# TensorE's warm-up products start from the first constant written, on other weights, and are 71 instead of 46

**Trace summary.** The page is one execution under the profiler, slowest core; times in us unless marked ns, Lnnn a source line. Parts: engine busy times, 40 slices in busy tenths (PEclk is TensorE's granted clock), DMA queues, the critical chain, the costliest instruction groups (busy, mean ns, idle before and its releaser), DMA issues.

```text
span 155.6 us, 2675 instructions
## 1 busy us (share of the span) xinstructions
PE 145.3 (93%) x865; PEld 104.8 (67%) x865; DVE 114.7 (74%) x412; ACT 58.8 (38%) x158; POOL 47.2 (30%) x67
## 2 busy tenths in 40 slices
PE   0998999999999999999999999999999999999692
PEld 0965657857665677588886888865666665688471
DVE  2548999788788649898987897436788778348974
ACT  3173692277432552627734853012444341100000
POOL 8400003429913000000000000777777777500000
PEclk9999999999999999999999999999999999999998
DMA  3999999999999999200010210245352312159983
GB/s 101 319 358 369 423 421 388 349 349 348 349 348 349 349 348 354 83 0 0 26 54 0 74 47 0 63 127 118 103 121 77 90 44 80 58 161 346 405 318 125
DMA packets 21904, 31.26 MB, mean 201 GB/s; under 512 B 2018, under 2 KB 17928, under 8 KB 21891
## 3 DMA queue, kind: packets, MB, share of 16 engines
q1 hardware_dynamic: 20498, 27.71, 52.0%
q0 software_dynamic: 1392, 3.39, 8.1%
HBM read 23.65 MB, written 8.13 MB: 204 GB/s over the span
## 4 chain that ended last, share of the span: by engine, by line
PE 42%; DVE 21%; DMA 16%; issue 7%; ACT 5%; SPq 5%; POOL 1%; POOLq 1%; DVEq 0%; ACTq 0%
PE bank L1184 14%; PE bank L1518 9%; DMA w_sb<-in_L_wmod_dram 6%; DMA w_sb<-results 6%; PE bank L1379 5%; DVE bmax L838 3%; PE bank L1540 3%; PE bank L1502 2%; DMA arena<-token_rows,gather_idx 2%; SPq L384 2%; ACT prob L541 2%; DMA results<-arena,res_idx 2%; PE bank L1452 1%; PE bank L1531 1%; DVE rows L859 1%
## 5 line engine op out<-in xcount | busy, mean ns | idle before, releaser
L448 POOL DMA_INDIRECT arena<-token_rows,gather_idx x16 | 16.3, 1016 | 51.4 <-DVE gather_idx L960 46.8
L1327 PE MATMUL bank<-arena 128*128 128x256 f32 x72 | 17.2, 382 | 0.4 <-issue 0.4
L1518 PE MATMUL bank<-w_sb,arena 128*64 128x256 f32 x128 | 17.0, 387 | 0.0
L1327 PEld LDWEIGHTS bank<-arena 128*128 128x128 f32 x72 | 13.1, 190 | 3.0 <-issue 1.5
L431 POOL TENSOR_TENSOR base<-aT,mod 128x256 f32<-128x256 f32 x8 | 5.9, 734 | 24.9 <-DVE aT L765 20.0
L541 ACT ACTIVATE prob<-bank,nmax 128x512 f32<-128x512 f32 (+3 forms) x12 | 6.9, 576 | 13.9 <-DVE nmax L842 13.9
L457 POOL DMA_INDIRECT results<-arena,res_idx x11 | 11.0, 998 | 3.4 <-issue 2.7
L1518 PEld LDWEIGHTS bank<-w_sb,arena 128*64 128x64 f32 x128 | 8.3, 136 | 5.2 <-issue 2.0
L560 ACT ACTIVATE h2T<-bank,modc 128x128 f32<-128x128 f32 x16 | 6.5, 455 | 10.4 <-PE bank L1335 10.4
L1301 PE MATMUL bank<-arena 128*128 128x512 f32 (+3 forms) x24 | 9.9, 493 | 0.3 <-issue 0.3
L1305 PE MATMUL bank<-arena 128*128 128x512 f32 (+3 forms) x24 | 10.1, 504 | 0.0
(11 more groups left out here) (169 smaller groups left out, 311.6 us busy)
## 6 DMA issues: line engine op xcount, KB each, us to landing
w_sb<-in_L_ffn_w_dram SPq DMA_DIRECT2D x12, 1024.0 KB, 12.3
results<-prob SPq DMA_DIRECT2D x1, 4096.0 KB, 16.7
w_sb<-results SPq DMA_DIRECT2D x6, 512.0 KB, 8.2
token_rows<-rows SPq DMA_DIRECT2D x8, 144.0 KB
xin<-in_L_attn_x_dram SPq DMA_DIRECT2D x4, 256.0 KB, 5.1
w_sb<-in_L_wmod_dram SPq DMA_DIRECT2D x1, 1024.0 KB, 9.8
w_sb<-results SPq DMA_DIRECT2D x4, 256.0 KB, 7.0
out_dram<-base SPq DMA_DIRECT2D x8, 128.0 KB, 3.2
```

The source lines that it names most:

```text
L448: nc.gpsimd.indirect_dma_start(out=slot_in[:, r, :], out_offset=None, in_=rows_d, in_offset=bass.IndirectOffsetOnAxis(ap=gather_idx[:, r:r ...
L1327: last = t.matmul(bank[6][:, 0:H], probT[:, i % 2, j, :], vo[:, j, :], start=(j == 0), stop=(j == i))
L1518: last = t.matmul(bank[4 + g % 2][CAP * side:CAP * side + CAP, 2 * F * r:2 * F * r + 2 * F], slotT[:, k, CAP * e:CAP * e + CAP], w13_sb[:, ...
```

**Starting point.**

| what | value |
|---|---|
| median of three (lowest, highest) | 156.94 us (156.55, 157.51) |
| profiled execution: its own time, and its span | 157.38 us, 155.6 us |
| granted TensorE clock, mean over the span | 0.997 |
| TensorE busy (matmul) | 145.3 us, 93% |
| VectorE, ScalarE, GpSimd busy | 114.7, 58.8, 47.2 us |
| shares of the chain that ended last: TensorE, VectorE, DMA | 42%, 21%, 16% |
| SyncE issues the load of `wmod_a` (L345) | at 2.21 us |
| SyncE issues the load of `wmod_b` (L347) | at 4.53 us |

**Reference program.**

```python
mod = (_silu(L0_c) @ L0_wmod).reshape(L0_c.shape[0], 6, 1, -1)
sa, ca, ga, sb, cb, gb = (mod[:, 0], mod[:, 1], mod[:, 2], mod[:, 3], mod[:, 4], mod[:, 5])
...
h = _layernorm(x, axis=-1) * (1 + ca) + sa
x = x + ga * _L0_attn_ref(h, L0_attn_qkv, L0_attn_o_proj, L0_attn_gamma, L0_attn_beta)
h = _layernorm(x, axis=-1) * (1 + cb) + sb
x = x + gb * _L0_ffn_ref(h, ...)
return x
```

**Change tried.** GpSimd writes `ones_bf` first and counts it on a semaphore of its own; `eps` takes its place in the count of `consts`, so that five counts still mean that `ident_bf` is there. TensorE waits for `ones_bf` alone, does 71 products of `ones_bf` with itself in place of 46 of `ident_bf` with `ones_bf`, and waits for the five constants after them. The diff is whole:

```diff
@@ semaphores
+        ones_ready = sem("ones_ready")
         consts = sem("consts")
@@
-        WARM = 46
+        WARM = 71
@@ def _(pool):
             g = nc.gpsimd
+            g.memset(ones_bf[:, :], 1.0).then_inc(ones_ready, 1)
             g.memset(prob[:, :, :], 0.0).then_inc(consts, 1)
-            g.memset(eps[:, :], LN_EPS)
+            g.memset(eps[:, :], LN_EPS).then_inc(consts, 1)
             g.memset(ones_f[:, :], 1.0).then_inc(consts, 1)
-            pool.wait_ge(consts, 2)
+            pool.wait_ge(consts, 3)
             g.affine_select(out=ident[:, :], in_=ones_f[:, :], pattern=[[-1, P]], compare_op=ALU.is_equal,
                             fill=0.0, base=0, channel_multiplier=1).then_inc(consts, 1)
-            g.memset(ones_bf[:, :], 1.0).then_inc(consts, 1)
-            pool.wait_ge(consts, 4)
+            pool.wait_ge(ones_ready, 1)
             g.affine_select(out=ident_bf[:, :], in_=ones_bf[:, :], pattern=[[-1, P]], compare_op=ALU.is_equal,
                             fill=0.0, base=0, channel_multiplier=1).then_inc(consts, 1)
@@ def _(pe):
             def keep_warm(count):
 
                 for _ in range(count):
-                    t.matmul(bank[1][:, 0:P], ident_bf[:, :], ones_bf[:, :], start=True, stop=True)
-
+                    t.matmul(bank[1][:, 0:P], ones_bf[:, :], ones_bf[:, :], start=True, stop=True)
+
+            pe.wait_ge(ones_ready, 1)
+            keep_warm(WARM)
             pe.wait_ge(consts, 5)
-            keep_warm(WARM)
             pe.wait_ge(silu_c_done, 1)
             pe.wait_ge(wmod_loaded[0], 16)
             mod_rows(0)
```

**After the run.** The kernel now needs 1.4% more time.

| | before | changed |
|---|---|---|
| median of ten (lowest, highest) | 157.00 us (156.17, 158.58) | 159.66 us (158.06, 161.39) |
| ratio, 95% interval | | 1.0143 (1.0097 to 1.0189) |
| profiled execution: its own time, span | 157.38, 155.6 us | 157.97, 156.1 us |
| TensorE busy | 145.3 us | 146.1 us |

The changed kernel is slower by 1.4%. Executions that lay more than 1.5% above the fastest are left out of the ratio, so it is smaller than that of the two medians. The twelve executions of the changed kernel (the ten of the median and two more) fall into groups by their mean granted clock: five at clock 1.000 take 157.97 to 158.66 us, five at 0.989 take 159.51 to 160.15 us, and two more, at 0.989 and 0.979, take 160.97 and 161.39 us. The profiled one is the fastest of them, at clock 1.000.

The account below looks back on a forecast made before the run. The prediction took the transfer of the last two thirds of the modulation weights, landing at 14.38 us, as the bound, not TensorE. Its terms summed to 0 on the chain, giving 156.9 us, between 156.2 and 157.8.

Parts of the forecast that it names:

- The warm-up starts at 1.05 us and what it gives back turns into a longer wait: Opening: first product from 3.71 to 1.05 us, modulation 0.1 to 0.4 us earlier, all off the chain, awaiting weights at 14.38.
- The sum on the chain is 0: Whole chain: the earlier start, longer warm-up, shifted GpSimd constants and zero-fill together change its length by 0 us.
- TensorE idles longer near the end and stays at 2.4 GHz, so I expect no loss: Gap before modulation, up to 1 us: harmless, since after 1.75 us near the end products still come every 0.21 us.
- The rival: the idle gap at 7 us or the early start brings the low clock from 7.9 us on, 161 us: Opening: at 1.2 GHz, 5.5 us of products take up to 11, passing 14.38 by about 4; slower by over 1%: 0.09.

**Why the prediction was wrong.**

The prediction gave 156.9 us, at most 157.8; ten executions of the changed kernel had a median of 159.66 us against 157.00.

With the start of the warm-up left as before and 25 narrower products more, in the same time, the kernel took 158.59 us against 156.70, and the scatter landed after 3.83 us. With the early start kept and the number of products back at 46, wider ones, it took 156.91 us against 156.96, and the scatter landed after 2.42 us. So the count costs and the start does not. That it costs by way of this block rests on nine profiles that all fit it, and not on a run that moved the block alone.

The Trainium skill, "Runtime: NRT & Kernel Launch", section "Instruction fetch mechanics", says that an engine's instructions are refilled by its own DMA queue in blocks of 16 KiB, 256 instructions. Estimated from that page, 50 of 256 instructions are a fifth of a block; the two blocks before stand at 122.9 and 138.3 us, 15.4 us apart, and a fifth of that is 3.0 us. The last block's shift of 3.2 us agrees; the one ahead of it did not move so, 122.9 us before and 122.8 in the changed kernel, and between 119.2 and 123.2 us in the other runs with 71 products, so the shift of a given block cannot be had from the count alone. The page calls the cost of a refill mostly hidden; for the engine that fetches, this trace agrees, as TensorE is busy for 118.45 us of the 120 from 20 to 140 us, and for 118.43 before, but the scatter, another engine's transfer, paid 1.4 us. "DMA: Bandwidth & Descriptors", section "Queues, rings and completion order", of the same Trainium skill has each DMA engine serve several queues in turn and a transfer's signal wait for the writes of that engine; the stragglers behind the block agree.

**The second part, the clock.** The late landing makes TensorE's wait for result rows, near 146 us, longer: 1.35 us before, 2.43 us in the changed kernel's profile. In some executions the clock then fell to 1.2 GHz. That was seen in one trace, that of the changed kernel with wider warm-up products, which left no gap before the modulation: its wait was 1.94 us, the clock was low for 3.4 us, from 148.3 to 151.7, and the last 22 products, which are on the chain, took 6.70 us and not 5.02. That the other executions with a mean clock of 0.989 lost it in the same place is taken from that trace and from the run with the wait filled. In the first measurement the five executions at clock 1.000 had a median of 158.31 us, 1.3 us over the kernel before, which is about what the late landing takes: it came 1.0 to 1.4 us later than before in the five profiles that show it. Those at 0.989 had a median of 159.76 us, 1.45 us more (the five that stand close together): the clock. Together that is 2.76 us, about the 2.66 us between the medians, since the middle execution of the ten is one of the second kind. With 24 products put into the wait no execution of nine had a clock under 0.999; beside it, four of twelve without them had 0.989, and so had, or had less, 17 of 38 in all runs with 71 warm-up products and the wait left open. The Trainium skill, "TensorE: Matmul & The Clock Gate", section "Part 1: The HAM clock gate", says that the array runs at half rate after idling and that the point of the change differs between runs of the same kernel; the trace shows the half rate, and the lists of executions the variation.

**Step by step.**

- *The warm-up starts at 1.05 us and what it gives back turns into a longer wait*: right. The warm-up started at 1.05 us, the modulation at 8.13 us (0.1 to 0.4 us earlier was said; it was 0.16), and the products on the last two thirds of the weights at 14.43 us, behind the same transfer as before. The idle time ahead of the modulation was 1.52 us, where up to 1 us was said; it cost nothing.
- *The sum on the chain is 0*: this is the step that failed. It costed the added products as time on TensorE in the opening, where indeed they cost nothing, and left out that they are instructions, which are fetched by DMA and shift later fetches. The fetch that they moved from 138.3 to 135.2 us made the last scatter land 1.43 us late, and the clock lost behind the longer wait added to it: 2.66 us between the medians, where the sum had 0.
- *TensorE idles longer near the end and stays at 2.4 GHz, so I expect no loss*: it took that wait as evidence that idling is harmless, and failed too. At the length that the wait had before, 1.35 us between products in the profile (1.75 between weight loads, as the prediction read it), it was harmless, and in 26 of 26 executions the mean clock was 0.998 or above. In the changed kernel, with waits of 1.81, 2.43 and 2.59 us in its three profiles, four of twelve executions had 0.989 and, in the first measurement, seven of twelve had that or less.
- *The rival: the idle gap at 7 us or the early start brings the low clock from 7.9 us on, 161 us*: it did not happen; that its 161 us lie near the 159.66 measured is luck. The clock is at 1.00 behind the gap of 1.52 us; with that gap filled the kernel still took 159.33 us, and the low clock stood at 148.3 us, behind another wait.

**What stays open.** With 88 narrower products in the same time the kernel took 160.48 us, where the account above gave 157. Its profiled execution, 157.66 us, showed no late landing; the other three took 160 to 162 us at a mean clock of 0.989 and left no trace. That more instructions cost by a second way is not excluded. Also, the moment of the block against the scatter's issue differs between executions of nearly the same stream (0.2 us in one profile, where the block was over before the scatter's packets ran, 1.2 to 1.4 us in the others with 71 products); that this makes the remaining spread of some 2 us is a reading of single profiles and was not tested.

**What to carry to other kernels.**

Instructions added early can move instruction fetches of their engine far behind them, and not all by the same time (here the last by 3.2 us, the one ahead of it by less than 0.1): after changing a count, compare where the instruction queue's blocks fall before and after against the transfers on the chain, above all the last small ones with nothing to hide behind. To keep an engine busy without that, make the products wider rather than more: 46 wide ones held the same early start at 156.91 us, where 71 took 158.65. And an idle time that is harmless at its present length is no evidence for a longer one.

**What the runs showed of the hardware.**

- One fetched block of instructions (0.02 MB) took one DMA engine for 0.9 to 1.4 us at the tail of the nine profiles. A scatter with packets that began as the block ended landed 3.4 to 3.9 us after its issue in five of five profiles, against 2.4 to 2.6 us otherwise.
- After idling 1.94 us TensorE's clock fell to 1.2 GHz from 148.3 to 151.7 us, though by then products were running again; after idle times of 2.4 to 2.8 us it stayed at 2.4 GHz in three other profiles. The length of the idle time alone does not settle it in one execution.
- Warm-up products of the changed kernel reached the faster pace at a varying moment, about 4.0 us in one profile and about 5.0 us in another, though the profile gives the granted clock as 1.00 throughout: the same 71 ended at 6.60 and at 7.05 us.
